# Feed-forward sums moved to TensorE and its rounding to ScalarE, in a Mamba, linear attention and feed-forward kernel

**Profiler page.** One profiled execution on the slowest core, in us unless ns is written; L12 is line 12 of the kernel. 1 busy time (PEld: TensorE's weight loads), 2 busy tenths in 40 slices (PEclk: granted clock), 3 DMA queues, 4 the chain that ended last, 5 costly groups with the idle time before them and its releaser, 6 DMA issues.

```text
span 2930.5 us, 29570 instructions
## 1 busy us (share of the span) xinstructions
PE 2274.7 (78%) x7408; PEld 783.4 (27%) x7408; DVE 2730.3 (93%) x2511; ACT 2539.7 (87%) x4107; POOL 2673.8 (91%) x708
## 2 busy tenths in 40 slices
PE   4777777788788878778878787887887888788666
PEld 1222222222222222223222222222222222222121
DVE  3999999999999999999999999999999999999943
ACT  3777888999899999999989999999999989889747
POOL 1999999999999999999999999999999999999931
PEclk8888899999899899999999989998899989999767
DMA  5444545455555555545555455554555545455420
GB/s 162 154 163 159 188 166 187 157 193 181 167 189 169 184 172 182 189 164 189 180 164 192 169 187 170 177 196 160 191 181 166 188 166 183 163 179 190 136 68 22
DMA packets 160136, 494.01 MB, mean 169 GB/s; under 512 B 21088, under 2 KB 21088, under 8 KB 142976
## 3 DMA queue, kind: packets, MB, share of 16 engines
q1 hardware_dynamic: 159968, 492.11, 51.2%
HBM read 400.15 MB, written 91.88 MB: 168 GB/s over the span
## 4 chain that ended last, share of the span: by engine, by line
POOL 29%; issue 25%; DVE 20%; PE 15%; ACT 9%; DMA 1%; DVEq 0%; POOLq 0%; SPq 0%; ACTq 0%
POOL R L530 20%; DVE R L910 11%; PE G L1085 7%; POOL D L524 7%; PE G L1106 5%; DVE D L896 3%; ACT DA L679 2%; DVE dl L919 2%; DVE h L995 1%; ACT sp L659 1%; PE Y L1130 1%; POOL du L517 1%; DVE yv L926 1%; ACT PB L671 1%; POOL xt L541 1%
## 5 line engine op out<-in xcount | busy, mean ns | idle before, releaser
L910 DVE TENSOR_TENSOR_SCAN R<-DA,R,D 128x512 f32<-128x512 f32 x1344 | 1642.6, 1262 | 45.8 <-ACT DA L679 45.0
L530 POOL TENSOR_TENSOR R<-R,Cs 128x2048 f32<-128x2048 f32 x384 | 1595.4, 4178 | 20.7 <-DVE R L910 19.6
L679 ACT ACTIVATE DA<-ds,kept_w 128x512 f32<-128x512 f32 x1536 | 1035.1, 682 | 160.5 <-DVE R L910 149.3
L524 POOL TENSOR_TENSOR D<-us,Bs 128x2048 f32<-128x2048 f32 x192 | 871.5, 4539 | 79.3 <-DVE R L910 66.6
L1130 PE MATMUL Y<-R,kept_w 128*32 128x512 f32 x3072 | 440.4, 646 | 206.5 <-POOL R L530 165.5
L1106 PE MATMUL G<-un,wcv 96*128 96x512 f32 x1024 | 542.8, 678 | 61.4 <-ACT rs L692 50.9
L896 DVE TENSOR_TENSOR D<-us,PB 128x2048 f32<-128x2048 f32 x192 | 433.1, 2256 | 11.3 <-DMA us<-lo_d 11.3
L1106 PEld LDWEIGHTS G<-un,wcv 96*128 96x128 f32 x1024 | 223.1, 224 | 397.4 <-issue 293.6
L910 DVE TENSOR_TENSOR_SCAN R<-DA,D 128x512 f32<-128x512 f32 x192 | 222.3, 1200 | 7.6 <-ACT DA L679 7.6
L1085 PE MATMUL G<-sq,kept_w 96*96 96x512 f32 x256 | 176.7, 780 | 39.4 <-ACT sq L685 39.2
L1085 PE MATMUL G<-tn,MT 97*96 97x512 f32 x112 | 93.5, 931 | 144.4 <-DVE dl L919 144.4
(11 more groups left out here) (140 smaller groups left out, 3005.9 us busy)
## 6 DMA issues: line engine op xcount, KB each, us to landing
Bs<-bc_d SPq DMA_DIRECT2D x128, 512.0 KB, 4.1
us<-lo_d SPq DMA_DIRECT2D x64, 1024.0 KB, 7.1
ds<-lo_d SPq DMA_DIRECT2D x64, 1024.0 KB, 6.0
Cs<-bc_d SPq DMA_DIRECT2D x128, 512.0 KB, 4.6
us<-hi_d SPq DMA_DIRECT2D x64, 512.0 KB, 5.2
ds<-hi_d SPq DMA_DIRECT2D x64, 512.0 KB, 5.3
lo_d<-dl SPq DMA_DIRECT2D x64, 256.0 KB, 2.0
lo_d<-du SPq DMA_DIRECT2D x64, 256.0 KB, 2.0
```

The costliest lines, as they stand in the source:

```text
L524: nc.gpsimd.tensor_tensor(shaped(D[:, s % NDBU, :, :], s), low(us, s) if s in LOWS else high(us), of_states(Bs, s), ALU.mult).then_inc(dbu ...
L530: nc.gpsimd.tensor_tensor(shaped(R[:, s, :, 0:T], s), shaped(R[:, s, :, 1:S], s), of_states(Cs, s), ALU.mult).then_inc(hc_done.sem, 1)
L679: nc.scalar.activation(DA[j % NDA][:, :], ds[:, i, :], ACT.Exp, scale=A[:, j:j + 1]).then_inc(exp_done.sem, 1)
L910: nc.vector.tensor_tensor_scan(R[:, s, q, 1:S], DA[j % NDA][:, :], D[:, s % NDBU, q, :], before, ALU.mult, ALU.add).then_inc(scanned.sem, 1)
```

**Old kernel.**

| | before |
|---|---|
| median of 3 runs | 2932.22 us (2931.52 to 2935.80) |
| profiled execution, its span | 2932.34 us, 2930.5 us |
| VectorE (DVE) busy | 2730.3 us, 93% |
| GpSimd (POOL) busy | 2673.8 us, 91% |
| ScalarE (ACT) busy | 2539.7 us, 87% |
| TensorE (PE) busy | 2274.7 us, 78% |
| scans in 1000 to 1600 us | 336, that is 14 chunks |
| granted TensorE clock | 0.895 of full speed |

**Reference program.**

```python
def reference(x, ...):                       # x: 8 x 96 x 64 x 64, so 8 batches of 4,096 tokens
    # layer 0: group norm (32 groups), then a selective state space block
    xz = u @ in_proj_w.T; xm, z = xz[..., :192], xz[..., 192:]
    xm = silu(causal_conv4(xm) + conv_b)
    dt, Bm, Cm = split(xm @ x_proj_w.T)      # 6, 16, 16
    delta = softplus(dt @ dt_proj_w.T + dt_proj_b)
    h_t = exp(delta * A) * h_{t-1} + delta * Bm * xm      # 192 channels x 16 states
    y = ((h_t * Cm).sum(-1) + xm * D) * silu(z)
    x = x + layer_norm(y @ out_proj_w.T) * ln_gamma + ln_beta
    # layer 1: attention without softmax, then a feed-forward in rounded floats
    t = t + attention(layer_norm(t)) @ Wff + bff
    q8, q16 = round to 8-bit e5m2, round to 16-bit e5m10
    h = relu(q16(q16(q8(layer_norm(t)) @ q8(W1)) + q8(b1)))
    t = t + q16(q16(q8(h) @ q8(W2)) + q8(b2))
```

**Modification.**

- Attention's output is no longer added to x1 by VectorE. `MT` now holds two folded matrices, the attention map and the same map after centring, and TensorE accumulates `MT @ tokens + cen @ x1` for the layer norm, and later `MT @ tokens + ident @ x1` as the sum `x2` in PSUM. The bias `bff` is folded in.
- The result (`x2` from PSUM plus `y16`) is added by VectorE, one iteration later, no longer by GpSimd.
- The rounding of the hidden layer with its relu goes from VectorE to ScalarE.
- Softplus is `ln(1 + exp(x))` with `max(min(., 40), x)`; the separate `Abs` and `Exp(-|x|)` go.
- Group statistics use 128 rows of 3,072 elements, not 96 rows of 4,096; those of the first three batches are taken from one load each (before: two).
- The constants come in two loads, and the x of batches 1 and 2 after the second.
- The order of all engines' queues is new; `z` has 3 buffers for 4, `xt` 3 for 2, `tn1` 2 for 1.

```diff
-FEED_ACT = [("h2", 4), ("y16", 5), ("rs", 2), ("h0", 3), ("sq", 1), ("h1", 3)]
+FEED_ACT = [("hc0", 1), ("hc1", 1), ("hb0", 1), ("hc2", 1), ("hb1", 1), ("sq", 0), ("hb2", 1), ("yc", 2), ("h8", 1),
+            ("yb", 2), ("ln", 0), ("rs", 0)]
...
 # GpSimd
-            def result(m):
-                pool.wait_ge(f_yb.sem, f_yb.at(m))
-                nc.gpsimd.tensor_tensor(tile, y16[:, :], tile, ALU.add).then_inc(f_out.sem, 1)
...
 # ScalarE
             def parts(k, v, src):
                 act.wait_ge(back_mm.sem, back_mm.at(k, 2 + v))
-                nc.scalar.activation(sp[:, v, :], src[:, :], ACT.Abs).then_inc(sp_done.sem, 1)
+                nc.scalar.activation(dl[:, v, :], src[:, :], ACT.Exp).then_inc(sp_done.sem, 1)
             def softplus(k):
-                nc.scalar.activation(sp[:, :, :], sp[:, :, :], ACT.Exp, scale=-1.0).then_inc(sp_done.sem, 1)
-                nc.scalar.activation(sp[:, :, :], sp[:, :, :], ACT.Ln, bias=1.0).then_inc(sp_done.sem, 1)
+                nc.scalar.activation(dl[:, :, :], dl[:, :, :], ACT.Ln, bias=1.0).then_inc(sp_done.sem, 1)
...
-                if n == 2:
-                    nc.scalar.copy(src[:, 0:1], zero[:, 0:1]).then_inc(f_zero.sem, 1)
+            def hidden_round(m):
+                nc.scalar.activation(h8[:, :, :], h16[:, :, :], ACT.Relu, saturate=False).then_inc(f_h8.sem, 1)
...
 # VectorE
-                    last = nc.vector.scalar_tensor_tensor(out=dl[:, v, :], in0=src[v][:, :], scalar=0.0,
-                                                          in1=sp[:, v, :], op0=ALU.max, op1=ALU.add)
+                    last = nc.vector.scalar_tensor_tensor(out=dl[:, v, :], in0=dl[:, v, :], scalar=LINEAR,
+                                                          in1=src[v][:, :], op0=ALU.min, op1=ALU.max)
...
-            def add_attention(m, o):
-                nc.vector.scalar_tensor_tensor(out=tile, in0=o[0:C, :], scalar=bff, in1=tile,
-                                               op0=ALU.add, op1=ALU.add).then_inc(f_x2.sem, 1)
-            def hidden_round(m, bank):
-                nothing = bank[:, 0:1].unsqueeze(1).to_broadcast([128, 3, T])
-                nc.vector.tensor_tensor(h8[:, :, :], h16[:, :, :], nothing, ALU.max, saturate=False)\
-                    .then_inc(f_h8.sem, 1)
+            def result(m, o):
+                dve.wait_ge(f_x2.sem, f_x2.at(m))
+                dve.wait_ge(f_yb.sem, f_yb.at(m))
+                nc.vector.tensor_tensor(x1_of(m), o[0:C, :], y16[:, :], ALU.add).then_inc(f_out.sem, 1)
...
 # TensorE
-                one(o[0:C, :], MT[:, :], tile).then_inc(f_apply.sem, 1)
-                one(o[0:C, :], cen, tile).then_inc(f_cen.sem, 1)
+                mm(o[0:C, :], MT[:, batch(m) % 2, 1, :], tokens_of(m), start=True, stop=False)
+                mm(o[0:C, :], cen, x1_of(m), start=False, stop=True).then_inc(f_cen.sem, 1)
+            def x2_sum(m, o):
+                mm(o[0:C, :], MT[:, batch(m) % 2, 0, :], tokens_of(m), start=True, stop=False)
+                mm(o[0:C, :], ident, x1_of(m), start=False, stop=True).then_inc(f_x2.sem, 1)
...
 # SyncE, prologue
-            sp_eng.dma_start(kept_w[:, :], I["kept"]).then_inc(w_in, 16)
+            sp_eng.dma_start(kept_w[:, 0:soon], I["kept"][:, 0:soon]).then_inc(w_in, 16)
...
                 if known(g) and g == -AHEAD:
+                    sp_eng.dma_start(kept_w[:, soon:], I["kept"][:, soon:]).then_inc(w_rest, 16)
                     sp_eng.dma_start(gx[1], xb[1]).then_inc(gx_in[2], 16)
+                    sp_eng.dma_start(gx[2], xb[2]).then_inc(gx_in[3], 16)
```

More of the change, by code:

```diff
@@ L20 @@
 LEAD = 2
+ROW = C * L // 128
+GT = ROW // CH
+FIRST = 3
+ZS = 3
+XS = 3
+LINEAR = 40.0
 AHEAD = 2
-ON = 4
+ON = 5
 LOWS = {0: (0, 0), 1: (0, 1), 2: (1, 0), 3: (1, 1)}
@@ L302, in build, with x1_of, tokens_of @@
         LEFT = list(range(LAST + 1 - CH, LAST + 1))
-        LATE_CEN, LATE_VAR, LATE_UP, LATE_APPLY, LATE_DOWN = (G0, G1), G2, (DA[0], DA[1], Y), PB, G3
+        LATE_CEN, LATE_VAR, LATE_UP, LATE_X2, LATE_DOWN = (G0, G1), G2, (DA[0], DA[1], Y), PB, G3
+        def x1_of(m):
+            if known(m) and m == LAST:
+                return x1[:, :]
+            return xt[:, m % XS, :] if early(m) else tx[:, place(m), :]
+        def tokens_of(m):
+            if known(m) and m == LAST:
+                return th[:, :]
+            return tn1[:, m % 2, :] if early(m) else tn[:, place(m), :]
         def low(buf, s):
@@ L355, in load_stats @@
                 own_wait(sp_eng)
-                t = place(k) * T
-                sp_eng.dma_start(xg[:, :], I["x"][batch(k), :, t:t + T]).then_inc(s_in, 16)
+                t = place(k) * GT
+                sp_eng.dma_start(xg[:, :], rows[batch(k)][:, t:t + GT]).then_inc(s_in, 16)
             def keep_x1(k):
@@ L732, in iteration @@
                     decay(g, 0, 1)
-                if early(g - 11):
-                    hidden(g - 11, 2, G1)
-                if place(g + 2) == 0 and later(g + 2):
-                    group_scale(g + 2, G2)
+                if there(g + 1):
+                    front_evac(g + 1, 3, G1)
                 if there(g - 2):
-                    token_copy(g - 2, G0)
+                    inv_std(g - 2, 1)
                 if there(g):
@@ L745, in iteration @@
                     decay(g, 1, 0)
+                    decay(g, 1, 1)
                 if there(g + 1):
                     state_rows(g + 1, G0)
+                if there(g - 2):
+                    token_copy(g - 2, G2)
                 if there(g):
-                    decay(g, 1, 1)
                     decay(g, 1, 2)
+                    decay(g, 1, 3)
+                if early(g - 11):
+                    output(g - 11, G1)
+                if there(g):
+                    decay(g, 2, 0)
                 if there(g + 1):
                     parts(g + 1, 0, G3)
-                if there(g):
-                    decay(g, 1, 3)
-                if there(g + 1):
                     parts(g + 1, 1, G0)
                 if there(g):
-                    put_b(g, 3)
+                    decay(g, 2, 1)
                 if there(g + 1):
@@ L761, in iteration @@
                 if there(g):
-                    decay(g, 2, 0)
-                    decay(g, 2, 1)
+                    decay(g, 2, 2)
+                if there(g - 1):
+                    square(g - 1, 0, G1)
+                if there(g):
+                    put_b(g, 3)
+                    decay(g, 2, 3)
+                if early(g - 10):
+                    square_x2(g - 10, G2)
                 if there(g + 2):
@@ L814, in iteration @@
                 if there(g):
+                    decay(g, 3, 3)
+                    decay(g, 4, 0)
+                if there(g + 2):
+                    front_evac(g + 2, 1, G1)
+                if there(g - 1):
+                    square(g - 1, 1, G0)
+                if there(g):
+                    decay(g, 4, 1)
+                if there(g + 2):
+                    front_evac(g + 2, 2, G3)
+                if there(g):
+                    decay(g, 4, 2)
+                if early(g - 10):
+                    hidden(g - 10, 0, G2)
+                if there(g):
+                    decay(g, 4, 3)
+                if place(g + 3) == 0 and later(g + 3):
+                    group_square(g + 3, G1)
+                if early(g - 10):
+                    hidden(g - 10, 1, G3)
+                if there(g):
+                    decay(g, 5, 0)
+                if there(g + 1):
+                    put_b(g + 1, 0)
+                if there(g):
+                    decay(g, 5, 1)
+                if there(g - 1):
+                    inv_ln(g - 1, 1, G2)
+                if early(g - 10):
+                    hidden_bias(g - 10, 0)
+                    hidden_bias(g - 10, 1)
+                    hidden(g - 10, 2, G2)
+                if there(g):
                     decay(g, 5, 2)
-                if there(g + 2):
-                    front_evac(g + 2, 3, G2)
+                if place(g + 3) == 0 and later(g + 3):
+                    group_scale(g + 3, G3)
+                if early(g - 10):
+                    hidden_bias(g - 10, 2)
                 if there(g):
@@ L839, in step, with stats @@
                 dve.wait_ge(w_dve, steps[0])
-            def stats(n, halves):
-                for c in range(CH):
-                    if c % (CH // len(halves)) == 0:
-                        dve.wait_ge(halves[c // (CH // len(halves))], 16)
+            def stats(n, parts):
+                per = ROW // T // len(parts)
+                if n:
+                    dve.wait_ge(gn_aggr.sem, gn_aggr.at(CH * n - CH))
+                for c in range(ROW // T):
+                    if c % per == 0:
+                        dve.wait_ge(parts[c // per], 16)
                     ins = nc.vector.bn_stats(bst[:, c, :], gx[n][:, c, :])
@@ L1005, in iteration @@
                     scan(g, 0, 1)
+                if there(g - 2):
+                    token_norm(g - 2, G0)
```

(175 more changed lines are left out.)

400 lines of the change are left out of this document (174 added, 226 removed).

**Predicted.** VectorE, GpSimd and ScalarE, almost without gaps and holding each other up, were taken to bound the loop. Loop, end and prologue summed as 2932 - 73 + 11 - 8 = 2862 us, 8 in 10 between 2832 and 2905.

**Outcome.** New time over old: 0.9625, so faster.

| | before | after |
|---|---|---|
| median | 2933.24 us (4 runs) | 2824.2 us (2820.86 to 2824.62, 4 runs) |
| profiled execution's span | 2930.5 us | 2822.8 us |
| until the first scan starts | 64.3 us | 51.9 us |
| first scan to last scan | 2734.4 us | 2623.1 us |
| from the last scan to the end | 131.8 us | 147.8 us |

The ratio is 0.9625, 95% interval 0.9608 to 0.9642: 109 us faster. Of the 107.7 us between the two spans, the prologue gave 12.4 and the loop 111.3, and the end took 16.0.

The account below looks back on a forecast made before the run.

Parts of the forecast that it names:

- the main mechanism: Steady loop: VectorE loses roughly 1.7 us a chunk, GpSimd its 1.17 us result; ScalarE gains 0.1 to 0.3 us.
- the wait added to the busy floors: Loop: floors won't be reached, so 41.5 us a chunk, 1.35 us less, for 54 scanned chunks with feed-forward: 73 us.
- The floors: Loop, busy time per chunk after the change: 40.3 us on VectorE, 40.4 on GpSimd, 39.7 on ScalarE.
- ScalarE's little slack: Loop: ScalarE waited for scans only 15.0 us in 14 chunks, so about 1 us of slack; other idle is TensorE and input waits.
- a floor of 41 us a chunk from 120 to 400 us: Early window, most chunks without feed-forward: GpSimd was 98% busy, taken as near a floor of 41 us.
- a wait of GpSimd for ScalarE in front of its result: GpSimd, said to lose this wait with its 1.17 us result: 45.0 us in 56 chunks, 0.8 each.
- The end: Last eight chunks, ScalarE carrying the pace: new rounding without softplus, 1.35 us for each of 8, 11 us more.
- The prologue: Before the loop: fewer statistics columns, an earlier convolution weight and one Exp less give back about 8 us.
- the extra matmuls on TensorE: TensorE, per chunk: two more matmuls, about 1.7 us, on an engine standing at 34.5 of 42.9 us.
- The 0.66 us in the forecast's sum: VectorE, per chunk: the gained result addition costs about 0.66 us.
- The way to a slower time that the forecast named: Loop: ScalarE meets TensorE's longer queue in wrong order, waits 3 us more; 43.5 us a chunk, about 2970 us; slower 0.05.

**Why the prediction was too cautious.**

The forecast was 2862 us (2832 to 2905); measured 2824. The direction was right, and so was the main mechanism: work leaves VectorE and GpSimd, which were both nearly full. The main cause of the gain: the 54 scanned chunks during which feed-forward work is done got 2.0 us shorter each (42.9 to 40.9 us, some 107 of the loop's 111 us). VectorE lost the rounding of the hidden layer (1.74 us) and the attention add (0.72) for a result of 0.66; GpSimd lost an instruction of 1.17 us, and its waits for scans fell from 19.1 to 3.2 us in 600; ScalarE took the rounding over (1.47 us) without getting longer (39.5 to 39.2 us a chunk), since softplus lost an Exp (1.05). With the rounding alone put back on VectorE, 102 us of the gain are gone.

- That no engine alone made the pace: shown for VectorE and GpSimd. With the rounding back on VectorE the changed kernel takes 2926 us (+102), with 1.03 us more on GpSimd in each of 56 chunks 2864 us (+40); and relieving GpSimd alone in the kernel before, by a result added on VectorE out of PSUM, gave 2937.6 us, that is 0.1% more. The old softplus put back costs 70 us (2894 us), but VectorE then waits 0.8 us a chunk for it, so that ScalarE's load is the reason is not shown. Each of the three additions costs 69 to 105% of its own length. The shares can't be added up. No run has the rounding moved and nothing else.
- The step that failed is the wait added to the busy floors, "I take 41.5 us a chunk, 1.35 us less, for the 54 scanned chunks that carry feed-forward: 73 us". It measured 40.9 us, and 111 us over the whole scanned stretch. The floors were about right: forecast 40.3 us on VectorE and 40.4 on GpSimd (its own terms give 40.2 and 40.3), measured 40.5 and 40.7. But the forecast put 1.1 us of waits on top, and only 0.2 to 0.4 came. Its reason was ScalarE's little slack: 39.7 us of work and the waits of before. In the trace of before ScalarE waited 25 of 600 us for things other than scans; after, about 8. Its idle time fell from 3.3 to 1.7 us a chunk, its work from 39.5 to 39.2. The forecast carried the old waits over as if they belonged to the work. That the new order of the queues took them away is likely, but it is read from the two traces; no run isolates it. A run with the result, the rounding and the softplus moved into the old order took 3316.5 us, but two faults of that run, a slow addition and late matmuls (both below), hide what the order itself is worth.
- The forecast also read a floor of 41 us a chunk from 120 to 400 us, where most chunks carry no feed-forward, and then stayed 0.5 us above it without a number for the difference. With 41 us in place of 41.5 its own sum would have been 2832 us.
- One price was misread: a wait of GpSimd for ScalarE in front of its result, "45.0 us in 56 chunks, 0.8 each". In the trace of before these are three waits (total us, times, longest us, below), all after the last scan; in the loop GpSimd never waited there. The term wasn't in the floor of 40.4 us, so the sum didn't suffer, but what GpSimd got back in the loop, its waits for scans, the forecast didn't price.

```profile
POOL xt L541 <- ACT y L727: 45.0, 3, 22.5
```

- The end, forecast 11 us longer, is 16 longer. For the last eight chunks the forecast added 1.35 us of rounding to a full ScalarE, and it measured that (1.49 us for a copy of 0.15). Missing were 2.4 us of waits for TensorE in each step; the steady pace went from 6.8 to 10.1 us a chunk, with 0.4 us less for the rest of a step. The new order there puts the copy of the hidden layer behind the norm of the same chunk, where before the chain was spread over steps; that this makes the waits is read from the order and the trace. ScalarE's timeline before and after (start, length, idle before it): the output copies of consecutive chunks, the first and the last of the eight among them, and in the second fence both waits of a step.

```profile
2881.73 0.58 ACT L725 CAST y<-G 96x512 f16<-96x512 f32 x1
...
2888.51 0.58 ACT L725 CAST y<-G 96x512 f16<-96x512 f32 x1
...
2895.28 0.58 ACT L725 CAST y<-G 96x512 f16<-96x512 f32 x1
...
2925.40 0.58 ACT L725 CAST y<-G 96x512 f16<-96x512 f32 x1 [2.24 <-PE G L1215]
```
```profile
2756.21 0.58 ACT L753 CAST y<-G 96x512 f16<-96x512 f32 x1
...
2775.29 0.57 ACT L753 CAST y<-G 96x512 f16<-96x512 f32 x1
...
2780.46 1.07 ACT L737 CAST h<-DA 128x512 f16<-128x512 f32 x2 [1.38 <-PE DA L1116]
...
2784.31 0.59 ACT L723 ACTIVATE fsq<-G 96x512 f32<-96x512 f32 x1 [1.05 <-PE G L1231]
...
2785.41 0.57 ACT L753 CAST y<-G 96x512 f16<-96x512 f32 x1
...
2817.68 0.58 ACT L753 CAST y<-G 96x512 f16<-96x512 f32 x1 [0.89 <-DVE R L1029]
```

  From the first output copy to the eighth it is 17.8 us longer (61.5 for 43.7; not every step runs at the steady pace), and from the last scan to the first copy 1.8 us shorter (81.2 for 83.0).
- The prologue, forecast 8 us shorter, is 12.4 shorter. The first norm starts at 13.2 us for 20.1, since the statistics are done after 9.7 us for 12.9 and the convolution's weights after 12.9 for 17.5; the shorter softplus adds 1 us. The last 4.6 us lie between GpSimd's first product (38.1 for 45.8 us) and the first scan (51.9 for 64.3), where B's rows are now loaded ahead of the products.

```profile
13.23 0.81 ACT L643 ACTIVATE un<-un,cgs 96x512 f32<-96x512 f32 x1
...
36.73 1.28 DVE L968 SCALAR_TENSOR_TENSOR dl<-dl,G 128x512 f32<-128x512 f32 x2 [5.83 <-ACT dl L683]
```

- The forecast had the extra matmuls on TensorE as a danger only. They are what makes the moved result cheap: TensorE's sum leaves x2 in PSUM, so VectorE's addition has one SBUF source and takes 0.66 us. With both sources in SBUF, in the kernel before, the same addition took 2.59 us in the median and the kernel 3053.5 us; with one source moved to PSUM 0.67 us and 2937.6 us. The 0.66 us in the forecast's sum was right by luck: it was put there without this condition.
- The way to a slower time that the forecast named, a ScalarE whose queue meets TensorE's in the wrong order, can happen: in the run at 3316.5 us ScalarE waited 2.9 us a chunk for the output projection and VectorE 3.4 us for the attention matmul, beside the slow addition. In the changed kernel both waits are absent from 1000 to 1600 us.

**What to carry to other kernels.**

When several engines are over 90% busy and hold each other through small buffers, take the busy time of the fullest one per round as the floor, and before adding the old waits to it, ask whether the change keeps the order that made them. Spare time on an engine at 96% was no slack here: price an addition at its full length until a run says otherwise, and look at who waits for what stands behind it. Before work is moved from GpSimd to VectorE, look at where both sources lie; if both are in SBUF, let TensorE or ScalarE leave one in PSUM.

**What the runs showed of the hardware.**

- In the kernel before, with the result moved to VectorE, the tensor_tensor with both sources in SBUF (96x512, f16 and f32) ran 0.68 to 6.72 us, median 2.59, beside a GpSimd that was 91% busy from 1000 to 1600 us, and one looked at ended 0.54 us after GpSimd's instruction. With one source in PSUM it ran 0.66 to 0.69 us. In the run with three parts moved into the old order its median was 4.52 us; two looked at began 0.2 us after a GpSimd product of 4.15 and 4.17 us and ended 0.5 us after it. The loss was mostly VectorE's: in the run with the median of 2.59 us GpSimd's products with C took 4.23 us on average, against 4.18 in the kernel before, about 20 us in 384 of them, where the 56 additions took 107 us more than with a source in PSUM.
- The granted TensorE clock rose from 0.92 to 0.97 of full speed in the window from 1000 to 1600 us, with TensorE 85% busy for 81% before; matmuls of the state sums went from 643 to 604 ns on average there. TensorE had two matmuls a chunk more, and its busy time went only from 34.5 to 34.8 us a chunk.
